# A Mamba and mixture-of-experts kernel: whole dt products, ranks and placing moved forward in a tile, and result sends that wait for the gate/up product

## The diff under test

`dt_in` makes four accumulated products with three copies of W_x side by side (96 columns), in place of four products of 32 columns each that `dt_keep` copied and `dt_total` added. In the middle tiles the second half of the shared down product and the ranks of two tiles ago stand elsewhere in TensorE's program, and placing (`place_rank` to `place_ids`) stands between the taps of the first convolution chunk in VectorE's. GpSimd sends two to three blocks of a tile a block sooner. The result sends of a quad wait once, for `gu_mm`, in place of `e_mul` for the first pair and `a_l` for the second, and the first five quads count one quad less.

```diff
@@ -125,8 +125,7 @@
         xT = p1sb("xT", [P, KD, T])
         xc = p1sb("xc", [P, KI, T])
         zs = p1sb("zs", [P, KI, T])
-        wx = p1sb("wx", [P, KI, R])
-        add_parts = p1sb("add_parts", [P, 3 * R])
+        wx = p1sb("wx", [P, KI, 3 * R])
         wdt = p1sb("wdt", [KDT, DI], F32R)
         dt = p1sb("dt", [KDT, T], F32R)
         w_hi_now = p1sb("w_hi_now", [P, WCOLS], F32R)
@@ -449,7 +447,9 @@
                     sp_.dma_start(win_f[:, :, c], win_from[:, :, c]).then_inc(s[name], 16)
             for i in range(3):
                 sp_.dma_start(wdt_f[i * R:(i + 1) * R, :], w_dt_T).then_inc(s["w_dt_in"], 16)
-            sp_.dma_start(wx[:, :, :], w_x_T.rearrange("(k p) n -> p k n", p=P)[:, :, 0:R]).then_inc(s["w_x_in"], 16)
+            for i in range(3):
+                sp_.dma_start(wx[:, :, i * R:(i + 1) * R],
+                              w_x_T.rearrange("(k p) n -> p k n", p=P)[:, :, 0:R]).then_inc(s["w_x_in"], 16)
             with nc.allow_non_contiguous_dma(reason="one row of 512 biases, once"):
                 for i in range(2):
                     sp_.dma_start(wdt_f[3 * R + i:3 * R + i + 1, :].rearrange("o (c p) -> o c p", p=P),
@@ -677,7 +677,7 @@
 
             def quads_begun(q):
 
-                return min(q + (5 if q < 5 else 4 if q < NQ // 2 else 3), NQ)
+                return min(q + (4 if q < NQ // 2 else 3), NQ)
 
             pool.wait_ge(s["keep_one"], 2)
             pool.wait_ge(s["keep_ready"], N // seq_len)
@@ -696,38 +696,34 @@
             def tile(t):
                 at_least(pool, "y_done", PAIRS * t + 1)
                 gate_product(t, range(2, KI))
-                if t > 2:
-                    send(t - 3, range(3, SUB))
                 if t > 1:
                     send(t - 2, range(0, 1))
-                if t == NT - 2:
-                    return
+                    send_behind(t - 2, 1, "halo_added", PAIRS * (t + 1) + 1)
                 at_least(pool, "norm_ready", t + 1)
                 gate_product(t + 1, range(0, 2))
                 if t > 1:
-                    send(t - 2, range(1, 2))
+                    send(t - 2, range(2, 3))
+                if t == NT - 2:
+                    return
                 halo(t + 2)
                 if t > 1:
-                    send(t - 2, range(2, 3))
+                    send(t - 2, range(3, SUB))
 
             def last_tile(t):
-                send(t - 3, range(1, 2))
-                at_least(pool, "norm_ready", t)
-                gate_product(t, range(0, KI))
-                send(t - 3, range(2, 3))
-                send_behind(t - 3, 3, "res_done", 2 * (t - 2) + 1)
-                send_behind(t - 2, 0, "y_done", PAIRS * t + 1)
-                send_behind(t - 2, 1, "h_done", KS * (t - 1) + 1)
-                send_behind(t - 2, 2, "ln_in", 2 * (t + 1))
-                send_behind(t - 2, 3, "norm_ready", t + 1)
-                send_behind(t - 1, 0, "x1T_l", KD * (t + 1))
-                send_behind(t - 1, 1, "t_l", 2 * KD)
-                send_behind(t - 1, 2, "e_mul", 1)
-                send_behind(t - 1, 3, "a_l", 1)
-                send_behind(t, 0, "res_done", 2 * (t + 1))
-                send_behind(t, 1, "a_l", 2)
-                send_behind(t, 2, "a_l", 3)
-                send_behind(t, 3, "e_mul", 4)
+                gate_product(t, range(2, KI))
+                send(t - 3, range(3, SUB))
+                send_behind(t - 2, 0, "res_done", 2 * (t - 2) + 1)
+                send_behind(t - 2, 1, "y_done", PAIRS * t + 1)
+                send_behind(t - 2, 2, "h_done", KS * (t - 1) + 1)
+                send_behind(t - 2, 3, "ln_in", 2 * (t + 1))
+                send_behind(t - 1, 0, "norm_ready", t + 1)
+                send_behind(t - 1, 1, "x1T_l", KD * (t + 1))
+                send_behind(t - 1, 2, "t_l", 2 * KD)
+                send_behind(t - 1, 3, "e_mul", 1)
+                send_behind(t, 0, "a_l", 1)
+                send_behind(t, 1, "res_done", 2 * (t + 1))
+                send_behind(t, 2, "a_l", 2)
+                send_behind(t, 3, "a_l", 3)
             first_tile()
             for t in range(1, NT - 1):
                 tile(t)
@@ -742,8 +738,8 @@
                 at_least_alone(pool, "y_evac", q + 1)
                 at_least_alone(pool, "y_id_done", 2 * (SUB * q + tiles_of(q)))
                 for i in range(tiles_of(q)):
-                    if i % 2 == 0:
-                        at_least_alone(pool, "a_l" if i else "e_mul", quads_begun(q))
+                    if i == 0:
+                        at_least_alone(pool, "gu_mm", quads_begun(q))
                     nc.gpsimd.indirect_dma_start(
                         out=y_buf, out_offset=bass.IndirectOffsetOnAxis(ap=y_ids[:, q % IDS, i:i + 1], axis=0),
                         in_=y_sent[:, i, :], in_offset=None, bounds_check=TOP * N - 1, oob_is_err=False) \
@@ -787,18 +783,11 @@
 
             def dt_in(t):
                 at_least(pe, "z_evac", KI * t + KI - 1)
-                at_least(pe, "dt_lo", t)
                 for c in range(KI):
                     at_least(pe, "xc_done", KI * t + c + 1)
-                    mm = pe.matmul(psum[c * R:(c + 1) * R, DT_BANK, :], wx[:, c, :], xc[:, c, :],
-                                   start=True, stop=True)
+                    mm = pe.matmul(psum[0:3 * R, DT_BANK, :], wx[:, c, :], xc[:, c, :],
+                                   start=c == 0, stop=c == KI - 1)
                 mm.then_inc(s["wx_mm"], 1)
-
-            def dt_total(t):
-
-                at_least(pe, "dt_kept", t + 1)
-                pe.matmul(psum[0:3 * R, DT_BANK, :], add_parts[:, :], dt_parts, start=True, stop=True) \
-                  .then_inc(s["dt_sum"], 1)
 
             def dt_out(t, chunks):
                 at_least(pe, "dt_lo", t + 1)
@@ -931,18 +920,19 @@
                 first_transposes()
                 dt_in(1)
                 gate(0)
-                dt_total(1)
 
             def tile(t):
                 x_proj(t + 1, 0)
                 dt_out(t, range(0, 2))
+                if t > 1:
+                    shared_down(t - 2, range(2, SUB))
                 gate_turn(t - 1)
                 x_proj(t + 1, 1)
                 z_proj(t + 1, 0)
+                if t > 1:
+                    ranks(t - 2, t)
                 dt_out(t, range(2, KI))
                 shared_up(t - 1, 0)
-                if t > 1:
-                    ranks(t - 2, t)
                 x_proj(t + 1, 2)
                 out_proj_by_pairs(t)
                 z_proj(t + 1, 1)
@@ -953,12 +943,7 @@
                 shared_down(t - 1, range(0, 2))
                 transposes(t)
                 dt_in(t + 1)
-                if t < NT - 2:
-                    shared_down(t - 1, range(2, SUB))
-                    dt_total(t + 1)
                 gate(t)
-                if t == NT - 2:
-                    dt_total(t + 1)
 
             def spin(n, bank=SPARE_BANK):
 
@@ -985,10 +970,8 @@
             x_proj(0, 3)
             z_proj(0, 3)
             spin(7)
-            pe.wait_ge(s["w_x_in"], 16)
+            pe.wait_ge(s["w_x_in"], 48)
             dt_in(0)
-            pe.wait_ge(s["adder_ready"], 3)
-            dt_total(0)
             pe.wait_ge(s["wdt_h"], 1)
             pe.wait_ge(s["wdt_l"], 1)
             pe.wait_ge(s["dt_ones"], 1)
@@ -1178,14 +1161,8 @@
                     at_least(act, "halo_added", PAIRS * t + c // 2 + 1)
                     A(xc[:, c, :], xc[:, c, :], ACT.Silu).then_inc(s["xc_done"], 1)
 
-            def dt_keep(t):
+            def dt_high(t):
                 at_least(act, "wx_mm", t + 1)
-                at_least(act, "dt_sum", t)
-                at_least(act, "h_done", KS * (t - 1))
-                A(dt_parts, psum[:, DT_BANK, :], ACT.Copy).then_inc(s["dt_kept"], 1)
-
-            def dt_high(t):
-                at_least(act, "dt_sum", t + 1)
                 at_least(act, "wdt_mm", KI * t)
                 A(dt[0:3 * R, :], psum[0:3 * R, DT_BANK, :], ACT.Copy).then_inc(s["dt_hi"], 1)
 
@@ -1230,8 +1207,6 @@
             def shared_silu(t, i):
 
                 at_least(act, "sgu_mm", KS * t + i + 1)
-                if i == KS - 1:
-                    at_least(act, "dt_sum", min(t + 2, NT))
                 A(sg[:, i, :], psum[:, 6, :], ACT.Silu).then_inc(s["ssilu"], 1)
 
             def shared_weights_high():
@@ -1292,7 +1267,6 @@
                 for i in PIECES_OF[t][2:3]:
                     weights_high(i)
                 x1T_high(t)
-                dt_keep(t + 1)
                 if more:
                     split_x(t + 2)
                 dt_high(t + 1)
@@ -1322,7 +1296,6 @@
             silu_z(0, range(3, KI))
             split_x(1)
             silu_xc(0, range(2, KI))
-            dt_keep(0)
             dt_high(0)
             act.wait_ge(s["gate_in"], 16)
             A(gw_hi, gw[:, :, :], ACT.Copy).then_inc(s["gw_h"], 1)
@@ -1977,28 +1950,30 @@
                 if not placed:
                     gate_logits(r)
```

(23 more changed lines are left out.)

## What the kernel has to compute

```python
xz = x @ W_in.T                                   # 256 -> 2 x 512
xc = silu(causal_conv4(xz[:, :512]) + conv_b)
dt = xc @ W_x.T[:, :32]
a  = softplus(dt @ W_dt.T + b_dt)                 # 32 -> 512
x  = layernorm(2 * x + (xc * a * silu(xz[:, 512:])) @ W_out.T)

scores = sigmoid(x @ gate_w.T)                    # 16 experts in 4 groups, 2 groups kept, then the best 4
y = sum over the 4 of  w_e * (silu(x @ Wg[e].T) * (x @ Wu[e].T)) @ Wd[e].T
shared = (silu(x @ Ws_g.T) * (x @ Ws_u.T)) @ Ws_d.T
out = layernorm(2 * x + y + shared)
```

## Baseline

| | before |
|---|---|
| median of 3 runs | 659.99 us (657.61 to 660.58) |
| profiled execution: time, span | 662.12 us, 660.4 us |
| granted TensorE clock, mean | 0.941 |
| PE busy | 544.3 us, 82% |
| DVE busy | 416.6 us, 63% |
| ACT busy | 376.1 us, 57% |
| POOL busy | 322.4 us, 49% |
| row sends of the first stage (L669) | 128 x 997 ns |
| result sends of the second stage (L747) | 136, 985 ns median |

### Its profile

The page is one execution under the profiler, slowest core; times in us unless marked ns, Lnnn a source line. Parts: engine busy times, 40 slices in busy tenths (PEclk is TensorE's granted clock), DMA queues, the critical chain, the costliest instruction groups (busy, mean ns, idle before and its releaser), DMA issues.

```text
span 660.4 us, 11746 instructions
## 1 busy us (share of the span) xinstructions
PE 544.3 (82%) x3143; PEld 459.7 (70%) x3143; DVE 416.6 (63%) x1123; ACT 376.1 (57%) x969; POOL 322.4 (49%) x361
## 2 busy tenths in 40 slices
PE   6897999999999999866686788788877778786884
PEld 5584767777676867555586687677877677776773
DVE  5795889888897988674442533333333365665686
ACT  4767677686858582813433544555554455556653
POOL 3502122675757576754654355554445555444510
PEclk9999999999999999997797788888898898899888
DMA  7973021323333223288354476444445676866578
GB/s 197 285 253 137 33 98 64 132 98 129 102 125 106 107 93 106 88 290 294 130 189 145 131 232 197 142 145 144 142 138 158 195 249 205 278 202 219 174 287 281
DMA packets 69094, 110.92 MB, mean 168 GB/s; under 512 B 11204, under 2 KB 52421, under 8 KB 68520
## 3 DMA queue, kind: packets, MB, share of 16 engines
q1 hardware_dynamic: 55800, 74.23, 36.2%
q0 software_dynamic: 12672, 35.67, 14.6%
q10 hardware_dynamic: 560, 0.27, 0.1%
HBM read 61.50 MB, written 49.69 MB: 168 GB/s over the span
## 4 chain that ended last, share of the span: by engine, by line
PE 32%; another core or an unknown queue 22%; ACT 19%; DVE 12%; issue 10%; DMA 2%; ACTq 2%; SPq 0%; POOL 0%; POOLq 0%; DVEq 0%
PE psum L824 4%; PE psum L758 4%; PE psum L760 4%; PE psum L759 4%; PE psum L902 3%; ACT y_out L1362 3%; DVE xc L1512 3%; ACT row L1362 2%; PE psum L1042 1%; ACT y_w L1373 1%; ACT y_pair L1362 1%; ACT y_ids L1371 1%; PE psum L793 1%; PE psum L1016 1%
## 5 line engine op out<-in xcount | busy, mean ns | idle before, releaser
L669 POOL DMA_INDIRECT x_buf<-row,row_id x128 | 127.6, 997 | 71.6 <-issue 45.9
L2122 DVE TENSOR_TENSOR e_act<-g_act,psum 128x512 f32<-128x512 f32 x36 | 24.6, 684 | 122.7 <-ACT g_act L1347 97.5
L1032 PE MATMUL psum<-ew_gu_hi,t_hi 128*128 x286 | 90.8, 318 | 1.8 <-issue 1.8
L661 POOL TENSOR_TENSOR m<-xc,zs 128x512 f32<-128x512 f32 x32 | 41.4, 1315 | 100.5 <-DVE shift L1590 57.4
L1034 PE MATMUL psum<-ew_gu_hi,t_lo 128*128 x286 | 87.3, 305 | 1.6 <-issue 1.6
L1033 PE MATMUL psum<-ew_gu_lo,t_hi 128*128 x286 | 87.3, 305 | 1.2 <-issue 1.2
L1347 ACT ACTIVATE g_act<-psum 128x512 f32<-128x512 f32 x36 | 21.6, 601 | 109.2 <-remote 100.1
L747 POOL DMA_INDIRECT y_buf<-y_out,y_ids x56 | 55.2, 985 | 58.1 <-ACT y_w L1373 22.1
L1512 DVE SCALAR_TENSOR_TENSOR xc<-psum,cw_taps,xc 128x511 f32<-128x511 f32 (+2 forms) x96 | 70.8, 739 | 5.3 <-ACT halo_x L1168 3.9
L1042 PE MATMUL psum<-ident,e_act 128*128 128x128 f32 x143 | 26.3, 312 | 53.0 <-DVE e_act L2122 44.3
L1032 PEld LDWEIGHTS psum<-ew_gu_hi,t_hi 128*128 128x128 f32 x286 | 61.8, 216 | 2.6 <-issue 2.6
(11 more groups left out here) (263 smaller groups left out, 1442.7 us busy)
## 6 DMA issues: line engine op xcount, KB each, us to landing
tiles_in<-x_buf SPq DMA_DIRECT2D x143, 144.0 KB
y_pair<-y_buf SPq DMA_DIRECT2D x20, 512.0 KB
y_in<-y_buf SPq DMA_DIRECT2D x12, 512.0 KB, 7.0
xT<-in_x_T SPq DMA_DIRECT2D x8, 512.0 KB
xtok<-in_x_tok SPq DMA_DIRECT2D x8, 512.0 KB
gu_hi_buf<-w_hi_now SPq DMA_DIRECT2D x8, 512.0 KB, 2.6
x_buf<-pad_row SPq DMA_DIRECT2D x17, 144.0 KB
raw_gu<-in_wg_T SPq DMA_DIRECT2D x16, 128.0 KB, 3.3
```

Of the source, the lines that this page charges most:

```text
L669: nc.gpsimd.indirect_dma_start(out=x_buf, out_offset=bass.IndirectOffsetOnAxis(ap=row_id[t % ROWS][:, b, k:k + 1], axis=0), in_=row[t % RO ...
L1032: pe.matmul(o, t_hi[par][:, k, r], w_hi, start=k == 0, stop=False)
```

## Forecast, written ahead of the run

The prediction took TensorE as the limit while the tiles are projected, and expert sends as off the chain except the last. Plus 5, minus 2, minus 4 made about 1 us faster: 658.5 us, range 653 to 665.

## Timing with the edit

The kernel now needs 4.9% less time.

| | before | after |
|---|---|---|
| median | 658.8 us (655.4 to 660.6, 4 runs, one more than above) | 626.63 us (624.0 to 628.4, 4 runs) |
| ratio, 95% interval | | 0.951 (0.946 to 0.957) |
| profiled execution: time, span | 662.12, 660.4 us | 626.84, 625.1 us |
| last tile's output projection begins (TensorE) | 282.8 us | 279.8 us |
| first gate/up matmul of the experts (TensorE) | 316.9 us | 314.8 us |

A forecast was written before the change was run, and what follows sets the result against it.

The forecast's parts named there:

- The step that failed: Expert stage: result sends claimed off the chain except for the last, so only the tail's minus 4 us was counted.
- the tail: End of the expert stage: last quad's four sends end near 627.5 us, 4 us sooner; load and norms follow, minus 4.
- The clock: Experiments' rival for the expert stage: sends only shift along, less time at the low clock gives the gain; no chance given.
- plus 5 us for whole dt products in the middle tiles: Six middle tiles, TensorE: dearer dt passes cost 7 us, moved down half and ranks take back 2 us of idle.
- minus 2 at the first and last tile: First and last tile, dt on the chain: ScalarE copy, handoff and total fall away, 1 us each, 2 in all.

## Looking back

### Why the prediction was wrong

The main cause of the 32 us (658.8 to 626.6 us) is the wait of the result sends. The new wait alone, with all else as before, took 0.950 of the time of the kernel before (0.939 to 0.961), and the kernel after with the old wait put back took 1.001 of it (0.996 to 1.007).

**The step that failed** was the sentence that in the expert stage the sends lie off the chain except for the last, so that only the tail was given a term. The four sends of a quad were on the ring, the loop of waits from quad to quad, that set the pace. GpSimd starts them 0.85 us after their release, they take 4.85 us, and ScalarE takes up the next gate/up product only about 1 us after the last of them, however early TensorE has it. The old release, VectorE's `e_mul`, comes 1.35 us after the count of the gate/up product; the new one is that count. So the ring went from 8.0 to 6.7 us, and the stage from the first to the last `e_act` multiply lost 34.0 us (298.4 to 264.4 us). With two sends a quad in place of four the quads fell to 5.6 us and the kernel to 597.5 us; with five they rose to 8.2 us and the kernel to 677.1 us.

The 34.0 us are not 35 times 1.35 us. The last 23 of the 35 distances between quads gave 24.7 us; the first twelve, uneven in both kernels, gave 9.3 us. In the middle of the stage part is lost again: the wait steps from four quads ahead to three, so the sends of quads 17 and 18 wait for the same count and eight stand in a row (485.18 to 495.18 us). The product that ended at 489.26 was taken up at 496.64, and this quad took 12.3 us. No run took this step out.

**It could have been read from the profile before.** The waits view, 380 to 620 us (us in total, times, longest us):

```profile
ACT g_act L1347 <- remote: 87.7, 22, 6.3
```

The kernel runs on one core, so there is no remote. The row means that nothing that the profile shows released ScalarE, 22 times, 4.0 us each, while `g_act` reads the gate/up product. The prediction does not speak of this idle time. TensorE was not at its limit either: it stood waiting for `e_act`, 33 us in the same window. Both engines waited, at 8.0 us a quad for long stretches, and that calls for a third party; the one with a fixed 4.85 us a quad was GpSimd.

**The clock was not the cause.** Windows of the kernel before, two quads (columns: busy us by engine, then the granted clock, DMA share and GB/s):

```profile
470.00:478.00 8.00, 5.99 (x39) 5.99 (x40) 2.58 (x4) 4.25 (x16) 3.94 (x4) 0.79 0.45 140
478.00:486.00 8.00, 7.17 (x60) 6.77 (x58) 2.58 (x4) 4.25 (x16) 3.94 (x4) 1.00 0.46 136
```

The first spends part of its time at 1.2 GHz, the second is at 2.4 GHz throughout, and both take 8.0 us. What was lost at the low clock was hidden in the ring. The mean clock of the stage rose from 0.91 to 0.95 while TensorE waited less.

**dt and its neighbours in the first stage: a number met by luck.** Forecast: plus 5 us for whole dt products in the middle tiles, minus 2 at the first and last tile, so plus 3. The work was sized rightly: eight passes of dt took 3.6 us against the forecast 3.5. Its cost was not. In the middle tiles a tile took 34.6 us, from 34.5 before (output projections of tiles 3 and 5 begin at 144.03 and 213.01 us before, at 143.74 and 212.95 after). So six tiles cost under 1 us, not 5: TensorE had 3.2 us more work between 40 and 240 us, but it went into its idle time, which fell from 9.7 to 6.5 us. The last tile's output projection even began 3.1 us sooner; no run says whether dt, placing or the row sends gave that. The 2.1 us by which the first expert multiply came later are of another kind, and the prediction had no term for them: TensorE began the experts' first product 2.1 us sooner, but its count was taken up at 326.71 in place of 324.63 us, 2.1 and 1.6 us after the last send of a row of twelve and of eight. In a later batch the kernel after with the old wait had its first multiply at 331.1 us, the kernel before with the new wait alone at 331.2 us. With the old wait put back the whole rest of the change is within 0.7% of nothing.

**The tail.** Forecast: minus 4, since the last four sends no longer wait for VectorE's last `a_lo`. Measured: 36.8 to 33.3 us from the last multiply to the end. This held, mechanism included. One row was misread: the prediction has the fourth send of quad 33 end at 631.75 us, but that is the third; the fourth ends at 633.04. The fourth ended 10.5 us after ScalarE took up the last gate/up count in the kernel before, 6.0 us after it in the kernel after, so 4.5 us sooner. Its landing and the load then took 1.3 us more (5.94 and 7.55 us, from 5.13 and 7.10).

The range failed because it was built around these terms, with no room for a stage of 298 us whose limit had not been named.

### What to carry to other kernels

When the rows of a repeated stage show every engine waiting at one constant period, and a wait's releaser is "remote" on a single core, look for the engine whose work in that period has a fixed length and add up release, work and hand-over until the sum is the period. Then halve or lengthen that work, one run each: it shows whether it is on the ring. A wait of off-path work can itself be a link of that ring; release such work by the earliest count that does the job. And when a total comes out near its forecast, compare where each stage's own work begins: here one term matched in number while the work behind it had moved the other way.

### What the runs showed of the hardware

In the expert stage counts of TensorE were taken up late when they fell among indirect DMAs that GpSimd issued without a break. With four sends a quad the gate/up count came 0.9 to 1.1 us after the end of the last, whether the product had ended 1.6 or 3.1 us before; with five 1.2 us after. With two sends, or two sends and 2.4 us of iotas, the product ended 2.5 us after the last send and its count came at once. But counts that fell among the two sends were held in these runs too: those 1.4 us after the first send's start came at once in most quads, those 1.9 us after it came about 1.0 us late in nearly all. In the trace's semaphore records of the kernel before, the counts of the gate/up product, of the two turns behind it and of the down product come at 486.64, 486.70, 486.76 and 486.89 us, though the rows of these instructions end between 483.6 and 485.9 us.

TensorE's ends are modelled, so the rows alone can't tell a late count from a late end. The Trainium skill (Perfetto Trace Analysis, Tensor Engine Instruction) says that a matmul's end in the profile is an estimate, and that the count is pushed only when PSUM has acknowledged all bytes. The trace agrees as far as it goes: with two sends the waiter starts 0.05 to 0.11 us after the estimated end, with four up to 3.1 us after it.

A send is a fixed 0.98 us on GpSimd with 0.30 us between two, and the rows of the last one land 5.1 to 5.9 us after its start. The Trainium skill (Perfetto Trace Analysis, DMA Instruction — SWDGE) says that the row of such a DMA ends when its descriptors have been generated and not when the data has moved, and the trace agrees with that gap.

What holds the counts was not found. Four sends in a row are not enough by themselves: in the first stage of the kernel before, up to 240 us, counts of TensorE that fell up to 4.3 us into four such sends came within 0.02 us of their instructions' ends, and in its expert stage the last gate/up product, which ended at 622.46, 3.0 us into four sends, was taken up at 622.50. The first stage of the kernel after does have late ones: a shared-expert product that ended 0.2 us behind eight row sends was taken up 1.1 us late (ended by its row at 120.42, taken up at 121.56), and so once in each of the next four tiles. Nor was it tried how long a break between two sends would let a count through, or one send with more rows in it.
